# One bank for the down sums, five that go round, every read of the state on GpSimd, and new orders

### Which function is being tuned?

```python
x = x + 0.5 * ffn(layernorm(x), ...)      # gate, up, down; hidden width 704; int weights minus 128, times scale
x = x + attn(layernorm(x), ...)
x = x + 0.5 * ffn(layernorm(x), ...)
# attn, after the projections r, k, v, g and decay = exp(-exp(w)):
def step(S, inp):
    rt, kt, vt, dt = inp
    kv = kt[..., :, None] * vt[..., None, :]
    ot = einsum('bhk,bhkv->bhv', rt, S + bonus * kv)
    return S * dt[..., :, None] + kv, ot
o = (o - mean) * rsqrt(var + EPS) * gn_w + gn_b    # per head
o = (o * silu(g)) @ Wo
```

### What was edited?

All sixteen reads of the state are on GpSimd, and one semaphore counts them. Five banks go round instead of four, the sums of the head norm's mean and variance among them; the down sums have one bank instead of two; bank 6 is left with the decays and the first two half transposes. The lists of calls of TensorE, VectorE, ScalarE and GpSimd are ordered anew. Of the new lists the parts below are shown; a line of "..." marks what is left out.

```diff
-POOL_READS = ((0, 1), (0, 3), (1, 0), (1, 2), (1, 3), (2, 0), (2, 2), (2, 3), (3, 0), (3, 1), (3, 2), (3, 3))
+POOL_READS = tuple((h, q) for h in range(NQ) for q in range(PAIRS))
...
-        read_ready = [sem("read_ready_dve"), sem("read_ready_pool")]
+        read_ready = sem("read_ready")
...
-            turns = {0: [0, 4], 4: [0, 2], 6: [0, 1], 7: [0, 1]}
+            turns = {0: [0, 5], 5: [0, 1], 6: [0, 1], 7: [0, 1]}
...
-                        take_next(4, ("down", v))
+                        take_next(5, ("down", v))
...
-                for reader in (1, 0):
-                    pe.wait_ge(read_ready[reader],
-                               sum(((a, q) in POOL_READS) == reader for a in range(h + 1) for q in range(PAIRS)))
+                pe.wait_ge(read_ready, PAIRS * (h + 1))
...
-                b = take_next(6, ("mean", h))
+                b = take_next(0, ("mean", h))
...
-                b = take_next(6, ("var", h))
+                b = take_next(0, ("var", h))
...
-            def read_state(h, q):
-
-                dve.wait_ge(scan_ready, HV * h + 2 * q + 2)
-                dve.wait_ge(r_ready, h + 1)
-                dve.tensor_tensor(vrep[:, h % 2, q, :, :], rt[:, h % 2, :].unsqueeze(1).to_broadcast([P, 2, TQ]),
-                                  state[:, h % 2, 2 * q:2 * q + 2, 0:TQ], ALU.mult).then_inc(read_ready[0], 1)
...
-                                   state[:, h % 2, 2 * q:2 * q + 2, 0:TQ], ALU.mult).then_inc(read_ready[1], 1)
-
...
+            gate_up(0, 3); transpose_x(1); gate_up(0, 4); gate_up(0, 5); gate_up(1, 0); gate_up(1, 1); gate_up(1, 2)
+            gate_up(1, 3); down(0, 0); transpose_x(2); gate_up(1, 4); down(0, 1); down(0, 2); down(0, 3); down(0, 4)
+            down(0, 5); gate_up(1, 5); gate_up(2, 0); gate_up(2, 1); gate_up(2, 2); transpose_x(3); gate_up(2, 3)
+            down(1, 0); down(1, 1); down(1, 2); down(1, 3); down(1, 4); down(1, 5); gate_up(2, 4); gate_up(2, 5)
+            transpose_x(4); gate_up(3, 0); gate_up(3, 1); down(2, 0); down(2, 1); gate_up(3, 2); gate_up(3, 3)
+            down(2, 2); down(2, 3); transpose_x(5); low_rank(0); down(2, 4); down(2, 5); mix_rates(0); gate_up(3, 4)
+            low_rank(1); project_w(0); gate_up(3, 5); project(0, "v"); project(0, "k"); gate_rate(0); value_rep(0)
+            decay_logit(0); down(3, 0); mix_rates(1); project(0, "r"); transpose_x(6); project(0, "g"); project_w(1)
+            project(1, "v"); project(1, "k"); bonus_sum(0); value_rep(1); down(3, 1); down(3, 2); down(3, 3)
+            down(3, 4); gate_rate(1); down(3, 5); project(1, "r"); key_sums(0); low_rank(2); decay_logit(1)
+            head_mean(0); mix_rates(2); project(1, "g"); head_var(0); project(2, "v"); transpose_x(7); project_w(2)
+            gate_rate(2); project(2, "k"); project(2, "r"); low_rank(3); value_rep(2); bonus_sum(1); output(0)
...
+            pads(); carry(0); half_stats(0); half_stats(1); half_split(0); middle_weights(); half_split(1)
+            norm_stats(1); hidden(0, 0); down_weights(0); norm_stats(2); hidden(0, 1); split_x(1); hidden(0, 2)
...
+            shift(0); hidden(3, 2); hidden(3, 3); shift(1); scale_delta(0, "w"); scale_delta(0, "v")
+            scale_delta(0, "k"); scale_delta(0, "r"); scale_down(2); hidden(3, 4); hidden(3, 5); norm_stats(6)
+            low_last(3); scale_delta(0, "g"); key_value(0, 0); key_value(0, 1); key_value(0, 2); key_value(0, 3)
+            scale_delta(1, "w"); scale_delta(1, "v"); scale_delta(1, "k"); scans(0, 0); bonus_in(0)
+            scale_delta(1, "r"); scans(0, 1); scans(0, 2); scans(0, 3); bonus_out(0); key_value(1, 0)
+            key_value(1, 1); key_value(1, 2); shift(2); scale_down(3); scale_delta(1, "g"); add_bonus(0)
+            key_value(1, 3); norm_stats(7); carry(1); bonus_in(1); centre(0); scale_delta(2, "w")
+            scale_delta(2, "v"); scans(1, 0); scale_delta(2, "k"); scans(1, 1); scale_delta(2, "r"); scans(1, 2)
+            head_scale(0); shift(3); scale_delta(2, "g"); gate_o(0); scans(1, 3); key_value(2, 0); key_value(2, 1)
...
+            half_normalise(0); half_normalise(1); half_high_x(0); half_high_x(1); weights(0); gate(0, 0); weights(2)
...
+            high_x(3); high_h(2, 0); gate(2, 1); gate(2, 2); high_h(2, 1); high_h(2, 2); normalise(4); gate(2, 3)
+            gate(2, 4); gate(2, 5); attn_x(0); high_h(2, 3); high_h(2, 4); high_h(2, 5); gate(3, 0); gate(3, 1)
+            gate(3, 2); normalise(5); high_h(3, 0); high_h(3, 1); gate(3, 3); attn_x(1); high_h(3, 2)
+            low_rank_tanh(0); gate(3, 4); low_rank_tanh(1); gate(3, 5); high_h(3, 3); decay_tanh(0); high_h(3, 4)
+            high_h(3, 5); values(0); keys(0); normalise(6); decays(0); receptance(0); gates(0); decay_tanh(1)
+            values(1); keys(1); attn_x(2); receptance(1); low_rank_tanh(2); decays(1); normalise(7); squares(0)
+            head_std(0); gates(1); attn_x(3); decay_tanh(2); values(2); norm_affine(0); keys(2); receptance(2)
+            low_rank_tanh(3); decays(2); normalise(8); decay_tanh(3); high_x(4); gates(2); squares(1); values(3)
+            head_std(1); keys(3); gate(4, 0); gate(4, 1); gate(4, 2); norm_affine(1); high_h(4, 0); gate(4, 3)
+            high_h(4, 1); high_h(4, 2); gate(4, 4); high_h(4, 3); high_h(4, 4); gate(4, 5); decays(3); normalise(9)
...
+            add_ffn(2); root(6); add_x(0, "r"); low_h(3, 3); low_h(3, 4); add_x(0, "g"); add_x(1, "w")
+            add_x(1, "v"); add_x(1, "k"); add_x(1, "r"); read_state(0, 0); read_state(0, 1); read_state(0, 2)
+            read_state(0, 3); add_ffn(3); add_x(1, "g"); root(7); add_x(2, "w"); add_x(2, "v"); read_state(1, 0)
+            add_x(2, "k"); add_x(2, "r"); add_x(2, "g"); read_state(1, 1); read_state(1, 2); read_state(1, 3)
+            root(8); add_x(3, "w"); add_x(3, "v"); add_x(3, "k"); add_x(3, "r"); read_state(2, 0); read_state(2, 1)
+            read_state(2, 2); read_state(2, 3); low_h(4, 0); low_h(4, 1); add_x(3, "g"); low_h(4, 2); low_h(4, 3)
+            root(9); low_h(4, 4); read_state(3, 0); read_state(3, 1); read_state(3, 2); read_state(3, 3); root(10)
+            low_h(5, 0); low_h(5, 1); low_h(5, 2); low_h(5, 3); low_h(5, 4); low_h(6, 0); root(11); low_h(6, 1)
...
```

More of the change, by code:

```diff
@@ new lines, in _ @@
+            gate_rate(2); project(2, "k"); project(2, "r"); low_rank(3); value_rep(2); bonus_sum(1); output(0)
+            decay_logit(2); mix_rates(3); key_sums(1); project(2, "g"); head_mean(1); project_w(3); transpose_x(8)
+            project(3, "v"); project(3, "k"); head_var(1); gate_up(4, 0); gate_up(4, 1); gate_up(4, 2)
+            gate_up(4, 3); gate_rate(3); gate_up(4, 4); bonus_sum(2); output(1); gate_up(4, 5); decay_logit(3)
+            key_sums(2); value_rep(3); head_mean(2); project(3, "r"); transpose_x(9); down(4, 0); down(4, 1)
@@ new lines, in _ @@
+            head_var(2); project(3, "g"); bonus_sum(3); gate_up(5, 0); gate_up(5, 1); output(2); gate_up(5, 2)
+            gate_up(5, 3); key_sums(3); gate_up(5, 4); head_mean(3); transpose_x(10); down(4, 2); down(4, 3)
+            down(4, 4); down(4, 5); head_var(3); gate_up(5, 5); gate_up(6, 0); gate_up(6, 1); gate_up(6, 2)
+            down(5, 0); output(3); gate_up(6, 3); down(5, 1); down(5, 2); down(5, 3); down(5, 4); down(5, 5)
+            gate_up(6, 4); gate_up(6, 5); transpose_x(11); down(6, 0); down(6, 1); down(6, 2); gate_up(7, 0)
@@ L552, in _ @@
+            gate_up(7, 1); gate_up(7, 2); gate_up(7, 3); down(6, 3); down(6, 4); down(6, 5); gate_up(7, 4)
+            gate_up(7, 5); down(7, 0); down(7, 1); down(7, 2); down(7, 3); down(7, 4); down(7, 5)
         @block.vector
@@ L821, in add_attn @@
                 dve.tensor_tensor(rows_of(h), halves(b[:, :]), rows_of(h), ALU.add).then_inc(attn_added, 1)
[L823 to L846, removed]
@@ L847, in _ @@
-            hidden(5, 5); head_scale(3); low_last(5); gate_o(3); hidden(6, 0); hidden(6, 1); hidden(6, 2)
-            add_attn(3); norm_stats(11); hidden(6, 3); hidden(6, 4); hidden(6, 5); scale_down(5); low_last(6)
-            split_x(7); scale_down(6); hidden(7, 0); hidden(7, 1); hidden(7, 2); hidden(7, 3); hidden(7, 4)
-            hidden(7, 5); low_tail(3); low_tail(4); low_last(7); add_last()
+            pads(); carry(0); half_stats(0); half_stats(1); half_split(0); middle_weights(); half_split(1)
@@ new lines, in _ @@
+            norm_stats(1); hidden(0, 0); down_weights(0); norm_stats(2); hidden(0, 1); split_x(1); hidden(0, 2)
+            hidden(0, 3); hidden(0, 4); norm_stats(3); hidden(0, 5); down_weights(1); low_last(0); hidden(1, 0)
+            hidden(1, 1); hidden(1, 2); split_x(2); scale_down(0); hidden(1, 3); hidden(1, 4); hidden(1, 5)
+            hidden(2, 0); norm_stats(4); low_last(1); split_x(3); hidden(2, 1); hidden(2, 2); scale_down(1)
+            hidden(2, 3); hidden(2, 4); hidden(2, 5); norm_stats(5); hidden(3, 0); hidden(3, 1); low_last(2)
@@ new lines, in _ @@
```

(80 more changed lines are left out.)

### Where does the old version spend its time?

One profiled execution on the slowest core, in us unless ns is written; L12 is line 12 of the kernel. 1 busy time (PEld: TensorE's weight loads), 2 busy tenths in 40 slices (PEclk: granted clock), 3 DMA queues, 4 the chain that ended last, 5 costly groups with the idle time before them and its releaser, 6 DMA issues.

```text
span 152.5 us, 3085 instructions
## 1 busy us (share of the span) xinstructions
PE 143.9 (94%) x1012; PEld 118.4 (78%) x1012; DVE 124.9 (82%) x278; ACT 98.6 (65%) x205; POOL 88.9 (58%) x111
## 2 busy tenths in 40 slices
PE   6899999999999999987999799999999999999990
PEld 3479999999786789455776478996699798899990
DVE  2367796849799999999999998999899996496563
ACT  3579999587366723517466386847786479986660
POOL 2314688763599498306898307887406880469910
PEclk9999999999999999999999999999999999999999
DMA  4999900000000000000000000000000000000502
GB/s 133 279 369 285 270 5 4 0 4 0 0 2 0 4 0 0 0 0 6 0 0 0 0 4 0 2 0 0 4 0 2 0 4 0 0 0 0 191 22 69
DMA packets 6751, 6.33 MB, mean 42 GB/s; under 512 B 912, under 2 KB 6224, under 8 KB 6736
## 3 DMA queue, kind: packets, MB, share of 16 engines
q1 hardware_dynamic: 6736, 6.14, 13.4%
HBM read 5.09 MB, written 1.05 MB: 40 GB/s over the span
## 4 chain that ended last, share of the span: by engine, by line
PE 75%; DVE 13%; ACT 5%; issue 5%; POOL 0%; DVEq 0%; ACTq 0%; POOLq 0%
PE bank L360 22%; PE bank L464 11%; PE bank L392 11%; DVE state L781 5%; PE bank L313 4%; PE bank L520 4%; PE bank L501 3%; PE bank L336 3%; PE bank L403 3%; PE bank L413 3%; PE bank L474 3%; PE bank L437 2%; PE bank L480 2%; PE bank L406 1%; PE bank L382 1%
## 5 line engine op out<-in xcount | busy, mean ns | idle before, releaser
L1074 POOL TENSOR_TENSOR hlo<-hf,hhi 128x256 fp32r<-128x256 f32 x38 | 29.0, 773 | 16.8 <-ACT hhi L933 16.6
L360 PE MATMUL bank<-xhi,wgu_r 128*128 128x256 f32 x176 | 37.1, 292 | 0.2
L360 PE MATMUL bank<-xlo,wgu_r 128*128 128x256 f32 x176 | 35.6, 284 | 0.0
L655 DVE SCALAR_TENSOR_TENSOR hf<-bank,tab,silu 128x256 f32<-128x256 f32 (+1 forms) x48 | 22.5, 482 | 9.3 <-ACT silu L923 6.0
L1087 POOL TENSOR_TENSOR mix<-mix,xlt 128x512 f32<-128x512 f32 x20 | 23.2, 1175 | 11.8 <-DVE mix L734 9.5
L923 ACT ACTIVATE silu<-bank,tab 128x256 f32<-128x256 f32 (+1 forms) x48 | 22.1, 469 | 11.7 <-PE bank L360 11.2
L360 PEld LDWEIGHTS bank<-xhi,wgu_r 128*128 128x128 f32 x176 | 27.5, 189 | 1.9 <-issue 1.3
L360 PEld LDWEIGHTS bank<-xlo,wgu_r 128*128 128x128 f32 x176 | 27.0, 189 | 0.3
L933 ACT ACTIVATE hhi<-hf 128x256 fp32r<-128x256 f32 (+1 forms) x48 | 19.1, 413 | 7.4 <-DVE hf L655 3.7
L781 DVE TENSOR_TENSOR_SCAN state<-bank,state,vrep 128x256 f32<-128x256 f32 x32 | 21.6, 733 | 0.1
L1094 POOL TENSOR_TENSOR vrep<-rt,state 128x512 f32<-128x512 f32 x12 | 15.6, 1309 | 6.6 <-DVE state L781 6.4
(11 more groups left out here) (103 smaller groups left out, 250.7 us busy)
## 6 DMA issues: line engine op xcount, KB each, us to landing
xs<-x SPq DMA_DIRECT2D x3, 256.0 KB, 6.5
out<-xs SPq DMA_DIRECT2D x3, 256.0 KB, 2.1
wgu_int<-wgu SPq DMA_DIRECT2D x1, 640.0 KB, 6.7
wgu_int<-wgu SPq DMA_DIRECT2D x1, 512.0 KB, 4.5
wd_int<-wd SPq DMA_DIRECT2D x1, 384.0 KB, 7.8
xs<-x SPq DMA_DIRECT2D x2, 128.0 KB, 2.1
wgu_int<-wgu SPq DMA_DIRECT2D x1, 256.0 KB, 2.9
wd_int<-wd SPq DMA_DIRECT2D x1, 256.0 KB, 6.9
```

What stands on the lines that cost most here:

```text
L360: ins = pe.matmul(to, wgu_r[:, c, w:w + P], part[:, at:at + 2, c, :] if wide else part[:, at, c, :], start=(n == 0 and c == 0), stop=(n == ...
L655: dve.scalar_tensor_tensor(hf[rows, n % RING, 0:w], b[rows, at:at + w], col(C_SU + j, rows), silu[rows, n % RING, 0:w], ALU.mult, ALU.mult ...
L1074: pool.tensor_tensor(hlo[:, j, 0:w], hf[:, n % RING, 0:w], hhi[:, j, 0:w].bitcast(fp32), ALU.subtract).then_inc(hlo_ready, 1)
```

### What were the times without the change?

| | before |
|---|---|
| median of 3 runs | 154.66 us |
| the profiled execution | 154.25 us, span 152.5 us |
| busy TensorE, VectorE, ScalarE, GpSimd | 143.9, 124.9, 98.6, 88.9 us |
| granted TensorE clock, mean | 0.999 of full |
| chain that ended last, by engine | TensorE 75%, VectorE 13%, ScalarE 5%, issue 5% |
| stretches of the chain off TensorE, in the middle | 57.2 to 65.6 us and 112.8 to 132.0 us |
| longest wait of TensorE for ScalarE's gstd | 0.8 us |

### What did the forecast say?

VectorE was taken as the full engine in the middle, TensorE near its limit only at the ends. About 2 us from reads plus 0.8 from banks, less 0.5 and 0.5, is 1.8 off 154.66: 152.9 us, between 150.8 and 155.8.

### Did it help?

Run time went down by 1.2%.

The changed kernel took 152.71 us, the median of four runs (152.19 to 152.96), against 154.41 us for the kernel before beside it; the ratio is 0.9877, 95% interval 0.9837 to 0.9917: a small gain of 1.2%, but clear of the noise. The profiled executions had spans of 152.5 us before and 151.1 us after.

A forecast was written before the change was run, and what follows sets the result against it.

The forecast's parts named there:

- The reads: Middle, attention quarters: VectorE loses four reads of the state, 2.7 us in all, of which about 2 us arrive.
- the rival that the prediction named: GpSimd's in-order queue delays key sums, table switches hit head norm's chain: about 1 us in two or three quarters, 156 us; slower 0.28.
- The reads on GpSimd: GpSimd takes the four reads at 1.31 us each, 5.2 us more; each quarter's key sums end about 0.6 us later.
- The banks: Fifth bank going round and decays not waiting for the head norm let TensorE run further ahead: about 0.8 us gained.
- The new orders: Lists of calls: several gate blocks put between a block's scaling and the next down matmul; no gain of their own counted.
- The single down bank: Each block's first down matmul waits for the scaling of the block before; gate blocks lie between, so nothing counted.
- The start: First gate weights' 0.61 us conversion moves behind the second half's transpose copy; first gate matmul starts some 0.5 us later.
- The table loads: ScalarE switches its function table twelve times instead of ten, at 1.28 us each: 2.6 us, of which 0.5 us charged.

### Why the time came out as forecast, and where the sum was wrong

The forecast was 152.9 us, 1.8 us off; measured were 152.71 us and 1.7 us off. The time and the engine that sets it in the middle, VectorE, were right. The sum behind the time was not: the banks' term failed, the reads are no term by themselves, and the new orders, the largest single difference in the runs, had no term. That all this came within 0.2 us of the forecast is luck.

**The reads: 2 of 2.7 us were to arrive.** Wrongly taken as a term by itself. The main cause of the gain is that VectorE, the full engine from 55 to 115 us (busy 14.1 to 14.6 of every 15 us before), no longer does four reads of the state, in orders and banks that can use it. In the changed kernel with just these four reads put back on VectorE the time was 155.72 us, 1.6 us more than the kernel before beside it, where the whole change is 1.7 us less (ratios 1.0101 and 0.9877), and TensorE waited 2.2 us for VectorE at three places where it hadn't waited. There the four reads took 3.8 us of VectorE, not 2.7, as two of them ran into reads of GpSimd; 3.0 us lost for 3.8 us is, as an estimate, about the forecast's rate. With the reads left on GpSimd and four equal products added to VectorE, TensorE waited for VectorE at those places again, and the time was 157.62 us. So in the new orders it is VectorE's time that counts and not who reads; other places in VectorE's list were not tried. But with the old orders and banks, the same move made the kernel slower, 155.33 us against 154.14: the key sums then waited 1.0 us for GpSimd's reads. That is the rival that the prediction named, key sums held up by GpSimd's queue. In the changed kernel TensorE waits for none of GpSimd's reads: its new order lays five down products, the gate rates and a projection between the spreading of quarter 1's values and the key sums of quarter 0.

**The reads on GpSimd: 1.31 us each, 5.2 us more.** Too dear: the sixteen took 19.3 us, 3.7 more than the twelve, at 1.22 us in the mean. Each quarter's key sums were to end on a slower read by this; in the kernel before, those of quarters 2 and 3 already ended on one of GpSimd's.

**The banks: 0.8 us was to come from them.** This step failed. The wait for the standard deviation went, as forecast, but the new banks in the old orders took 157.38 us, 3.2 us more than before (the profiled execution, the fastest of four, 155.82 us): a wait of 0.8 us for another reader took its place, and the single down bank held TensorE for 2.9 us. The banks alone give nothing; they allow an order. The new orders put a quarter's decays ahead of the head mean of the one before, which a common bank doesn't permit.

**The new orders: nothing was counted.** Banks and reads with the old orders took 159.32 us, 6.6 us more than the change. How much of those 6.6 us belongs to single moves in the lists isn't settled, and orders without the new banks were not run.

**The single down bank: nothing was counted.** Right for the changed kernel, where TensorE has no wait for the scaled down sum left in its list of waits; in the old orders, without the gate blocks between, it waited 2.9 us.

**The start: 0.5 us was charged.** Right for the conversion of the first gate weights: the first gate matmul stood 0.57 us behind ScalarE's copy instead of 0.15, 0.42 us more. With the conversion put back the distance was 0.15 us again, and the ratio to the kernel before 0.9843 instead of 0.9877; these intervals overlap, so a gain is likely and not shown. In the profiled pair the first gate matmul came 1.3 us later in all; the other 0.9 us lie in the warm-up, were not forecast, and their cause is open.

**The table loads: 0.5 us was charged for two more.** Twelve were counted in the trace, as forecast. One of them, at 94.11 us, lies on the chain that ended last with 1.14 us, ahead of the standard deviation of quarter 1; before, two lay on it, with 1.28 and 0.74 us. So no run shows the 0.5 us; what the two extra cost was not isolated.

Each of the two parts that were run alone made the kernel slower, by 1.0% (reads) and 2.0% (banks), and the two together by 3.4%; the terms of such a change can't be added up one by one.

### What carries over to other kernels?

When work is moved off a full engine, look in the lists of the others for what must fill the time until the slower engine delivers, here the key sums' wait of 1.0 us in the old order. A bank taken from an accumulator is free only where the order leaves its reader the time, and 2.9 us of waiting otherwise. Price banks, split and order as one decision, and test a part both by adding it to the old kernel and by taking it out of the new one: here moving the reads cost 1.2 us in the old kernel, and undoing the move cost 3.0 us in the new one.

### What was not expected of the hardware?

VectorE's product of two tensors in SBUF grew while GpSimd ran its own: in the changed kernel with four reads put back on VectorE, these took 951 ns in the mean and up to 1420 ns, and four extra products on VectorE beside sixteen reads of GpSimd 1127 ns, against 680 ns in the kernel before. Whichever started first kept its time: with the reads put back, VectorE's at 62.66 us took 0.66 us and GpSimd's, 0.16 us behind it, 1.55 us instead of 1.18; in the kernel before VectorE's read was always the first of such a pair. The changed kernel shows it too, in its timeline:

```profile
94.73 2.48 POOL L1084 TENSOR_TENSOR vrep<-rt,state 128x512 f32<-128x512 f32 x2 [0.57 <-DVE state L778]
...
96.30 1.45 DVE L802 TENSOR_TENSOR wgu_int<-wgu_int,gstd 128x512 f32<-128x512 f32 x1 [0.37 <-ACT gstd L992]
```

The head's scaling (L802) took 1.45 us while GpSimd's reads ran, against 686 ns in the mean before. The scans, whose decays come from PSUM, kept 729 to 733 ns in all four of these kernels. The page "SBUF — State Buffer" of the Trainium skill, section "SBUF: two separate sides", says that a VectorE instruction with two SBUF inputs and a GpSimd instruction that reads SBUF take a shared pair of ports as an exclusive lock, and that the later one blocks; the 1420 ns beside 657 ns agree with it. The reads put back so took 3.8 us of VectorE instead of 2.7 us.

TensorE's clock fell to its lower level (1.2 GHz) in two kernels after waits. With the new banks and reads in the old orders it was granted 0.57 of the full clock at 141.5 to 145.5 us, where TensorE had been busy 1.42 of 3.5 us; with the four extra products on VectorE 0.66 at 67 to 72 us, after 1.47 of 3 us. It didn't always fall: with the new banks alone the same wait of 2.1 us for the down sums left TensorE busy 0.90 of 3.0 us at 136 to 139 us, and the clock stayed at 1.00 in the 7 us that followed. In each of the two kernels the execution with the highest mean clock was the fastest, by 0.6 to 1.1 us, which is an estimate of what such a drop costs on top of the wait.

In the four profiles with the old start the first transposes began at 5.90, 6.32, 6.40 and 6.42 us, in the four with the new start or nearly the new one at 6.91, 7.10, 7.29 and 7.32 us, with the warm-up beginning at 1.29 or 1.30 us in all. The later they began, the longer the warm-up's weight loads had kept 0.33 to 0.34 us before they went to 0.19 us or ended. The conversion put back didn't bring it to the earlier time. Whether the change causes it or the executions differ by chance stays open; it is 0.5 to 1.4 us.
